# A transformer block with experts: float32r names for two kinds of transposes

**Profile.** The page is one execution under the profiler, slowest core; times in us unless marked ns, Lnnn a source line. Parts: engine busy times, 40 slices in busy tenths (PEclk is TensorE's granted clock), DMA queues, the critical chain, the costliest instruction groups (busy, mean ns, idle before and its releaser), DMA issues. The chain is left out here.

```text
span 3099.1 us, 49509 instructions
## 1 busy us (share of the span) xinstructions
PE 2991.5 (97%) x18052; PEld 2584.5 (83%) x18052; DVE 2262.2 (73%) x3547; ACT 1835.8 (59%) x3353; POOL 1115.0 (36%) x1127
## 2 busy tenths in 40 slices
PE   6999999999999999999999999999988999999998
PEld 4888888888888888888888888888877788888886
DVE  6888688668768886886887788778856565555653
ACT  4876678468848766784787477567743333333332
POOL 2225123412522252244135132513455443443443
PEclk9999999999999999999999999999979999999999
DMA  7122221321132232213212312321134565666563
GB/s 245 39 62 102 74 62 52 118 68 40 57 110 72 62 109 70 66 52 116 70 39 79 121 39 66 116 64 57 45 120 101 122 152 135 130 151 142 126 152 59
DMA packets 121619, 283.66 MB, mean 92 GB/s; under 512 B 22464, under 2 KB 30656, under 8 KB 110656
## 3 DMA queue, kind: packets, MB, share of 16 engines
q1 hardware_dynamic: 92736, 213.72, 21.1%
q0 software_dynamic: 28672, 67.13, 11.6%
HBM read 173.08 MB, written 74.15 MB: 80 GB/s over the span
## 5 line engine op out<-in xcount | busy, mean ns | idle before, releaser
L901 DVE TENSOR_TENSOR PT<-ring,PT 128x512 fp32r<-128x512 f32 x1024 | 662.0, 685 | 137.2 <-ACT PT L594 132.5
L1070 PE MATMUL O<-PT,V 128*128 128x256 f32 x4096 | 674.2, 290 | 0.0
L594 ACT ACTIVATE PT<-ring 128x512 fp32r<-128x512 f32 x1024 | 584.0, 601 | 148.3 <-PE O L1070 70.6
L826 DVE TENSOR_REDUCE nmax<-S 128x1 f32<-128x1024 f32 x512 | 619.8, 1211 | 37.2 <-PE S L1017 37.1
L1017 PE MATMUL S<-kd,qs 128*128 128x512 f32 x2048 | 597.9, 414 | 12.7 <-ACT prob L585 10.0
L1070 PEld LDWEIGHTS O<-PT,V 128*128 128x128 f32 x4096 | 576.9, 189 | 39.0
L585 ACT ACTIVATE prob<-S,nmax 128x1024 f32<-128x1024 f32 x512 | 573.2, 1120 | 48.7 <-DVE nmax L826 48.7
L506 POOL COPY oS<-oHL 64x256 f32<-64x256 f32 x256 | 100.5, 392 | 1235.1 <-ACT oHL L651 1227.8
L50 PE MATMUL ring<-ident,prob_words 128*128 128x128 f32 x4096 | 479.7, 241 | 25.9 <-DVE PT L901 21.3
L50 PEld LDWEIGHTS ring<-ident,prob_words 128*128 128x128 f32 x4096 | 423.1, 141 | 63.3 <-issue 51.6
L1017 PEld LDWEIGHTS S<-kd,qs 128*128 128x128 f32 x2048 | 346.6, 189 | 70.5 <-ACT prob L585 16.5
(11 more groups left out here) (156 smaller groups left out, 4066.4 us busy)
## 6 DMA issues: line engine op xcount, KB each, us to landing
kd<-kd SPq DMA_DIRECT2D x128, 256.0 KB, 3.7
xt<-w_dram SPq DMA_DIRECT2D x32, 1024.0 KB, 8.0
wqk<-wqk_split SPq DMA_DIRECT2D x24, 1024.0 KB, 4.8
xt<-x_dram SPq DMA_DIRECT2D x16, 1024.0 KB, 7.4
Rs<-rinv_rows SPq DMA_DIRECT2D x56, 256.0 KB, 3.4
PT<-wv_split SPq DMA_DIRECT2D x7, 2048.0 KB, 8.1
oT<-x_dram SPq DMA_DIRECT2D x24, 512.0 KB, 3.6
out_dram<-oT SPq DMA_DIRECT2D x48, 256.0 KB, 8.1
```

What stands on the lines that cost most here:

```text
L594: nc.scalar.activation(PT[:, 0, u // 2 % 2, 4 * c:4 * c + 4, u % 2 * P:u % 2 * P + P], ring[:, k % 2, :].rearrange("p (m q) -> p m q", m=4 ...
L826: nc.vector.tensor_reduce(nmax[:, s:s + 1], S[:, s % 2, :], AX.X, ALU.max, negate=True).then_inc(max_done, 1)
L901: nc.vector.tensor_tensor(PT[:, 1, here[0], here[1], here[2]], ring[:, k % 2, :].rearrange("p (m q) -> p m q", m=4), PT[:, 0, here[0], her ...
L1070: last_mm = nc.tensor.matmul(O[:, m % 2, 0:QC], V[:, t, head // 2, 2 * (head % 2):2 * (head % 2) + 2, :].rearrange("p h d -> p (h d)"), PT ...
```

**Timings so far.**

| what | us |
|---|---|
| median of 3 runs | 3112.73 (3101.38 to 3113.5) |
| the profiled execution | 3101.2, its span 3099.1 |
| TensorE matmuls busy | 2991.5 (97%) |
| VectorE busy | 2262.2 (73%) |
| ScalarE busy | 1835.8 (59%) |
| 256 transposes of the first normalisation (line 982) | 40.2 |
| 256 transposes of the second normalisation (line 1167) | 31.6 + 12.0 |
| 4096 transposes of the probabilities (line 50, float32r) | 479.7 |

**Task.**

```python
x = x + conv_attention(_ln_c(x), Wq, bq, Wk, bk, Wv, bv, Wo, bo)   # 8 heads of 64, softmax over 1024 tokens
t = _to_tokens(x)                                                  # (8, 1024, 512)
n = _ln_t(t)
affinity = softmax(n @ gate_weight, axis=-1).transpose(0, 2, 1)    # 16 experts
gating, index = top_k(affinity, 128)                               # per image and expert
x_in = n[index]
x_e = gelu(x_in @ w1 + b1) @ w2 + b2                               # per expert
t = t + scatter_add(zeros, index, gating[..., None] * x_e)
x = _from_tokens(t, x)
```

**Patch.** Three buffers get a second, float32r name at the same address (`xt_words`, `oT_words`, `spare_words`; the helper `words_and` makes the pair, and `prob` now uses it too). The transposes of both normalised rows read these names through `turned_bits`, which gives all three operands of the transpose as float32r. Sizes, order and waits stay as they were.

```diff
+        def words_and(name, shape):
+
+            with nc.sbuf_tensor(name + "_words", shape, F32R) as words:
+                pass
+            return words, sb(name, shape)
...
-        with nc.sbuf_tensor("prob_words", [P, 2, N], F32R) as prob_words:
-            pass
-        prob = sb("prob", [P, 2, N])
+        prob_words, prob = words_and("prob", [P, 2, N])
...
-        oT = sb("oT", [P, KC, N])
-        spare = sb("spare", [P, 2, C])
+        oT_words, oT = words_and("oT", [P, KC, N])
+        spare_words, spare = words_and("spare", [P, 2, C])
...
+        def res_words(i):
+
+            return oT_words[:, i // 2, (i % 2) * C:(i % 2) * C + C] if i < 6 else spare_words[:, i - 6, :]
...
                 for c in range(KC):
-                    last_t = nc.tensor.transpose(ring[:, k % 2, c * P:(c + 1) * P], xt[:, i, c * P:(c + 1) * P], ident)
+                    last_t = turned_bits(nc, ring[:, k % 2, c * P:(c + 1) * P], xt_words[:, i, c * P:(c + 1) * P], ident)
                 last_t.then_inc(ring_filled, 1)
...
                     for c in range(KC):
-                        last_t = nc.tensor.transpose(S4[:, 2 + i % 2, c * P:(c + 1) * P],
-                                                     res(i)[:, c * P:(c + 1) * P], ident)
+                        last_t = turned_bits(nc, S4[:, 2 + i % 2, c * P:(c + 1) * P],
+                                             res_words(i)[:, c * P:(c + 1) * P], ident)
                     last_t.then_inc(n2_filled, 1)
...
+        with nc.sbuf_tensor("xt_words", [P, NT, C], F32R) as xt_words:
+            pass
         xt = ctx.enter_context(nc.sbuf_tensor("xt", [P, NT, C], F32))
```

More of the change, by code:

```diff
@@ L117, in attention @@
 def attention(nc, x, wT, b_row, b_col, gate, out, n2_dram, aff_dram, ident, halves, best_a, pos_a,
-              xt, V, PT, w1, w2, idx, gates):
+              xt, xt_words, V, PT, w1, w2, idx, gates):
     wqk_dram, wv_dram = split_weights_dram(nc)
@@ L1230, in program @@
         attention(nc, x, wT, b_row, b_col, gate, out, n2, aff, ident[:, :].bitcast(F32), halves[:, :], best_a[:, :], pos_a[:, :],
-                  xt, V, PT, w1, w2, idx[:, :], gates[:, :])
+                  xt, xt_words, V, PT, w1, w2, idx[:, :], gates[:, :])
         experts(nc, aff, w1, w2, b1, b2, out.rearrange("b n c -> (b n) c"), n2.rearrange("b n c -> (b n) c"),
```

**Effect.** Slower: a run takes 0.94% more time than it did.

The kernel with the change takes 3130.63 us (median of 5 runs, 3126.87 to 3133.16), the kernel before 3101.74 us (5 runs, 3098.91 to 3113.5). The ratio is 1.0094, with a 95% interval of 1.0077 to 1.0111. The profiled execution took 3129.74 us against 3101.2; the mean granted clock of TensorE was 0.974 against 0.988.

What follows compares the result with a forecast made beforehand. The prediction took TensorE to set the pace at the seam between two images, in the second normalisation, with VectorE pacing the first; gains of 11 and 1 us gave 3112.7 - 12 = 3101 us, range 3086 to 3114.

Steps and rivals of the forecast that it cites:

- the clock: Seams between images: scatter of the granted clock; one fall, 616 to 650 us, loses about 7 us, one more or less per run.
- the sum of 12 us of gain: Whole kernel: 11 us from the second normalisation and 1 us from the first, taken off 3112.7 us.
- the strongest way to a slower kernel: Seams: shorter transposes leave TensorE less work, the clock falls in three seams more, 3122 us; slower in all: 0.08.
- Where the change acts: Seam between two images: TensorE sets the pace, four transposes and eight gate products in turn, 1.28 us a tile, no idle time.
- the 1 us that I counted: First normalisation, line 982: VectorE paces the groups, most of the transposes' saving turns into waiting, 1 us gained in all.
- 0.18 us for a group of four: Both normalisations: next product starts 0.29 us after four float32r transposes instead of 0.47, saving up to 0.18 us a group.
- 11 us for the second normalisation: Line 1167: nearly all 64 groups lie on the path, each tile gets shorter by the whole saving, 64 x 0.17 us.

**Why the prediction was wrong.**

**The cause of the slowdown is TensorE's clock.** With the transposes of the second normalisation in float32r, the granted clock fell from 1.00 to 0.50 (from 2.4 to 1.2 GHz) in all seven seams, the stretches between the steady parts of two images; in the trace of the kernel before it fell in one. In these seams 49 us of clock were lost instead of 7, and an image with a fall took 286.35 us where one without took 281.08. With these transposes put back to fp32 alone, no seam fell in the profiled run (3094.45 us; median of ten runs 3109.15, the kernel before 3101.37 beside them); with only these in float32r, all seven fell (3134.49 us).

**The step that failed is the clock.** I had seen one seam fall before, and took it for scatter that would stay the same but for chance; the sum of 12 us of gain put it at nothing. I named the fall of three seams more, with 3122 us, as the strongest way to a slower kernel, and gave all slower outcomes 0.08. That was the mechanism; it wasn't chance, and it took six seams more: 42 us of clock. The sign was in the profile: one of seven like seams had already fallen (0.80 on average), while the transposes and gate products took turns, and the change took work out of just this stretch.

**Where the change acts was half right.** I said that TensorE sets the pace of the second normalisation, by four transposes and eight gate products in turn for each tile of 128 tokens. The trace after shows the same order, without idle time of TensorE there. I also said that VectorE paces the transposes of the first normalisation, from one group in the first seam. In the other six seams before the change these groups follow each other about every 3.2 us, and none waits for VectorE. After the change TensorE does wait for it in four of seven seams (0.20 to 0.63 us a wait), and the time from the first of these groups to the second normalisation's first transposes is 315.8 us in the seven seams together, against 315.0 before. So the saving there did turn into waiting, and the 1 us that I counted didn't come.

**The size of the gain was wrong too.** I took 0.18 us for a group of four, by holding fp32 transposes among gate products against float32r ones that stand among large products, and 11 us for the second normalisation. The same two formats beside the same large products, in the first normalisation before and after the change:

```profile
307.08 0.60 PE L982 MATMUL ring<-ident,xt 128*128 128x128 f32 x4
307.44 3.02 PE L970 MATMUL O<-PT,nT 128*128 128x512 f32 x12
```

```profile
306.74 0.46 PE L50 MATMUL ring<-ident,xt_words 128*128 128x128 f32 x4
307.04 2.96 PE L979 MATMUL O<-PT,nT 128*128 128x512 f32 x12
```

There the next product starts after 0.30 us instead of 0.36, a gain of 0.06: most of the 0.18 us was the difference between two places. Among the gate products a tile went from 1.28 to 1.24 us, a gain of 0.04. The transposes started their successor after 0.36 us instead of 0.47, but the gate products then took 0.87 or 0.88 instead of 0.81. With 0.17 us for the first two tiles and 6 x 0.04 for the others a seam gained 0.41 us at full clock, an estimated 3 us in eight seams, where I had counted 11. The trace points to the loading of the stationary operand, twelve loads for a tile. TensorE's weight loads after the change:

```profile
341.38 0.48 PEld L50 LDWEIGHTS S<-ident,oT_words 128*128 128x128 f32 x4
341.81 0.97 PEld L979 LDWEIGHTS O<-gate_sb,Rs 128*128 128x128 f32 x8
342.61 0.50 PEld L50 LDWEIGHTS S<-ident,oT_words 128*128 128x128 f32 x4
```

Four loads take 0.43 us from start to start (0.47 before) and eight take 0.80 (0.81 before), and two tiles show no time without a load, neither after (2.47 of 2.47 us) nor before (2.57 of 2.57). If the loads set the pace, as this suggests, a faster pass behind them has little to give; no run changed the loads alone.

Over the whole kernel the gain is small as well: among 18 runs of the kernel before, the time grew by 0.82 us for each microsecond of clock lost (a straight line through time and (1 - clock) x span). After the change the runs lost 82.6 us on average, before 40.5; 42.1 x 0.82 = 34.5 us, and the mean time grew by 28.4 us. By this line the change saved an estimated 6 us; each half alone, by the same line, an estimated 0.4 us (first normalisation) and 2.4 us (second). The line comes from 31 to 50 us of lost clock and is carried on to 83, so this is rough, but in any case about half or less of the 12 us that I had summed up.

The sum also started too high: from 3112.7 us, the median of three runs of the kernel before, where five gave 3101.74. That brought the forecast nearer to the measured time by luck. The change itself was forecast at -12 us and measured at +29.

**More work in the stretch kept the clock up; the absence of gaps didn't, and a float32r transpose did less for it than an fp32 one.** TensorE showed no idle time from 339.4 us to the first fall at 343 us (busy 3.60 of 3.60 us). With every float32r transpose of the second normalisation issued twice, all seven seams still fell (3158.33 us); with four of each, six of seven stayed up in the one profiled run (3167.66 us). With one large product added behind the transposes of a tile, the loss of clock in the seams went from 49 to 31 us (3131.04 us), and with three, to none (3126.96 us). So either kind of work held the clock when there was enough of it, and the format alone doesn't decide. But it counts: eight float32r transposes a tile, 0.71 us until the next product, lost the clock in all seven seams, where four fp32 ones, 0.47 us, had kept it in six.

The Trainium skill, "TensorE: Matmul & The Clock Gate", section "What's actually happening", says that a hardware block sets the clock by how busy TensorE has lately been, and that half rate is the resting state. The two levels agree, and so does the end of the attention part in the kernel before: TensorE stood idle for 3.85 us, and the eight transposes at 2282.55 us then took 1.97 us, where eight took 1.04 in the first seam; the mean clock from 2280 to 2320 us was 0.51. The Trainium skill, "TensorE: Matmul & The Clock Gate", section "Part 4: PE-mode transpose", says that transposes don't count as busy in the same way. The run with twice as many agrees with that as far as it goes; the run with four of each doesn't, since the clock stayed at 1.00 in six seams where transposes took 1.38 of 2.26 us of a tile and the rest were the same gate products. Here the measurement decides: transposes counted.

What stays open: added work also makes a tile longer (1.24 us after the change; 1.59 and 2.26 with two and four of each transpose, 1.47 and 1.93 with one and three products), so that work and pace were not varied apart; the clock fell at 1.59 and at 1.47 us, so a slower pace by itself didn't hold it there, but idle time in place of the added work wasn't tried. Open too is why the first normalisation's float32r transposes alone came with a mean loss of clock of 47 us against 40, at a ratio of 1.0023.

**What to carry to other kernels.**

Before making TensorE's work cheaper, look at the granted clock of the very stretch, in every repetition of it. Where the stretch holds only small products and transposes, and one repetition has already fallen to half clock, the work that is taken out may be what kept the others up: here one of seven had fallen before, and all seven fell after. And take the price of an instruction from a place with the same neighbours: four transposes among large products (0.29 us until the next product) say little about four among small products (0.36 us, and the products behind them 0.06 us slower).

**What the runs showed of the hardware that was not expected.**

A TensorE without a gap in its records can still fall to half clock: here while four float32r transposes and eight products of 16 columns took turns, from 339.44 us to the fall at 343 us. Half clock then outlasted the stretch: the gate products of the first seam ended at 355 us, and the 4 us from 357 to 361 us still had a mean clock of 0.61.

Transposes of the same 128 x 128 blocks weigh differently on the clock by their format: with four fp32 ones a tile, 0.47 us until the next product, six of seven stretches kept full clock; with eight float32r ones, 0.71 us, none did, and with sixteen, 1.38 us, six of seven did again in the one trace taken.

Work without use can pay for itself: 144 products of 128 x 512, about 0.69 us for each tile that got three, left the kernel no slower than the change without them (1.0078 of the time of the kernel before, 1.0041 to 1.0115, against 1.0094, 1.0077 to 1.0111), since in the profiled run all seven falls were gone.
